# A four-layer graph network on one core: ScalarE's register loads spread over the steps, one 24-column matmul for layer 3's destination logits, and layer 2's one-hot columns read back from memory

## The chip, the cores and the metric

The kernel runs on one core of one Trainium2 chip. The metric is device time in microseconds of the whole program. Before the change three runs gave 5541.88, 5547.80 and 5553.52 us, median 5547.8 us.

## The reference, cut to what matters

There are 6250 nodes with 256 values each and 100000 edges, whose destinations come sorted in the way the kernel walks them. Four layers follow each other, each with a layer norm, a relu and a residual. Layers 2 and 3 are attention over the edges:

```
# layer 2                                             # layer 3
q, k, v = project(x);  ep = ef @ We + be              xp = x @ W;  a_src, a_dst, a_edge = ...   (8 heads)
scores = (q[dst] * (k[src] + ep)).sum(-1) * ew        alpha = leaky_relu(a_src[src] + a_dst[dst] + a_edge)
ex   = exp(scores - segment_max(scores)[dst])         ea   = exp(alpha - segment_max(alpha)[dst])
out  = segment_sum(ex * v[src]) / segment_sum(ex)     out  = segment_sum(ea * xp[src]) / segment_sum(ea)
```

Layer 1 is a plain `segment_sum(h[src] * norm)` over the edges.

## The kernel before, in words

The edges are walked in 832 steps of up to 128 edges (`NS`), each step belonging to one tile of 128 destination nodes. Four steps are a quad, 16 steps (`G`) are a group, and there are 52 groups. Every engine runs its own program over the same ticks, one tick a step, unrolled 32 ticks (`U`) to a loop body; in one tick each engine works on steps that lie a fixed number of ticks back. Engines meet by semaphores alone, and each engine's order within a tick is fixed by the code.

In `attention_edges` (called twice, `e2` with `scored` true for layer 2, `e3` for layer 3) the work of one step is this:

- GpSimd (POOL) issues an indirect DMA that gathers 128 rows of the node table into `got`, a ring of 32 steps (L1068). Before each quad it waits until VectorE has used up the quad that lay there (`s_wgt`).
- TensorE (PE) makes `pq`: in layer 2 the query rows of the 128 edges (a transposed one-hot times `acc`, L1302), in layer 3 the 8 destination logits of each edge, as three matmuls of 8 columns, one for each of three bfloat16 parts of `a_dst` (L1307).
- VectorE (DVE) adds the edge part to the gathered keys (L1237), multiplies by `pq` (L1250) and sums by head (L1255) in layer 2; in layer 3 one addition and a few small operations do for a group (L1101 to L1112). Then a chain of small operations per group finds running maxima over sorted edges (L1118 to L1201), some through PE and back.
- ScalarE (ACT) makes `ex` (L1358) for a group, and in layer 2 turns the one-hot rows read from memory (`selt`) from bfloat16 to float32 (L1348).
- DVE compares an iota with the destination column to make the one-hot columns `sel` of a quad (L1221), and weights the gathered rows by `ex` into `wgt` (L1224). That is the point at which `got` comes free.
- PE adds `sel` times `wgt` to one of four PSUM banks (L1281), 38 ticks after the step's tick (`U + LATE`, `LATE` = 6). In layer 3 it first issues two matmuls on zeros of 248 columns beside the sum in the same bank (`FILL`, L1279), which add nothing.
- ACT copies the finished bank to `acc` (L1369) and writes zeros into the bank that is next (L1334). Which bank and which place is in a table: three register loads of four values each (`offsets`), all three ahead of the first step of every quad. PE's step t needs the zeros of ACT's step t-2.
- Once a group, at tick `LATE`, DVE rescales the bank by `fac` (L1213). It has to wait there until PE has done every step of the group before, and until ACT has cleared.

SyncE (SP) issues the other loads: `selt` for each quad (L1047), the edge part and the flags for each group (L1053 to L1056).

`layer1_edges` is the same walk with a ring of 8 (`R`) and without attention. Beside it the kernel there makes the bfloat16 one-hot columns `selb` (L711), turns them on PE, and stores the rows to `one_hot_rows` in memory, from which layers 2 and 3 read.

Of the kernel before, what the change touches and what calls it, by code (L numbers as in the profile page):

```python
# [19 lines left out]
P = 128  # L20
N, E, D, ED = 6250, 100000, 256, 64
NT = -(-N // P)
# [12 lines left out]
OWN, CLEAR, LAST, SLOT = 0, 32, 64, 96  # L35
CH = P // H
# [6 lines left out]
ROOM = 16 * (P + AW)  # L43
FILL = 2
# [64 lines left out]
def walk_tables(nc, k, src, dst, ew, x, xr):  # L109
    with ExitStack() as c:  # L110
# [56 lines left out]
        with nc.Block() as block:  # L167
# [146 lines left out]
            def _(dve):  # L314
# [51 lines left out]
                own, clear, last, slot = (k.steps[n:n + 1, :] for n in (OWN, CLEAR, LAST, SLOT))  # L366
# [56 lines left out]
def globals_of(nc, c):  # L423
# [22 lines left out]
    k.steps = sb("steps", [P, NS], I32)  # L446
# [189 lines left out]

def layer1_edges(nc, k, table, we, be_row, ef):
# [4 lines left out]
    with ExitStack() as c:  # L642
# [19 lines left out]
        with nc.Block() as block:  # L662
# [11 lines left out]
            def _(sp):  # L674
                def body(it, u):
# [20 lines left out]
                for n in range(2):  # L696
                    sp.wait_ge(s_out[n], 32 * (NG // 2))
                    sp.wait_ge(s_put[n], 16 * (NS // 8))

            @block.vector  # L700
            def _(dve):
                def body(it, u):
# [12 lines left out]
                    if r % 4 == 0 and live(it, r, U, NS):  # L715
                        f, n = it * (U // 4) + r // 4, r // 4 % 2
                        dve.wait_ge(s_row, f + 1)
                        wait(dve, s_put[n], (it * (U // 8) + r // 8) * 16)
# [20 lines left out]
            def _(pe):  # L739
                at = [None]  # L740

                def body(it, u):
                    t = it * U + u
                    if live(it, u, U, NS):
                        if u % 4 == 0:
                            at[0] = offsets(nc, k.steps[OWN:OWN + 1, ds(t, 4)], mybir.EngineType.PE, (BANKS - 1) * 512)
# [3 lines left out]
                        nc.tensor.matmul(banks[:, ds(at[0][u % 4], D)], sel[:, u % 8, :], got[:, u % R, :], start=False,  # L750
# [32 lines left out]
            def _(act):  # L783
# [5 lines left out]
                at = [None, None, None]  # L789

                def body(it, u):
                    s = it * U + u
                    if u % 4 == 0:
                        for n, row in enumerate((LAST, SLOT, CLEAR)):
                            at[n] = offsets(nc, k.steps[row:row + 1, ds(s, 4)], mybir.EngineType.Activation,
                                            (NT - 1) * AW if row == SLOT else (BANKS - 1) * 512)
                    wait(act, s_mm, s)
                    wait(act, s_acc, s)
                    nc.scalar.activation(k.acc[:, ds(at[1][u % 4], D)], banks[:, ds(at[0][u % 4], D)], ACT.Copy  # L799
                                         ).then_inc(s_acc, 1)  # L800
                    act.wait_ge(s_clear, s + BANKS)
                    clear(ds(at[2][u % 4], D))
# [152 lines left out]
def attention_edges(nc, tag, k, table, first, a_dst, room):  # L955
# [4 lines left out]
    U, LAG, LATE = 2 * G, 40, 6  # L960
    FW = G * H
    scored = a_dst is None
    QB = U // 4
# [1018 lines left out]
```

## Time and profile before

| | |
|---|---|
| median of three runs | 5547.8 us |
| profiled execution | 5557.9 us, its span 5556.1 us |
| layer 1's edges | 579 to 1660 us of the span |
| layer 2's edges | 1909 to 3530 us |
| layer 3's edges | 4145 to 5410 us |
| busy over the span | PE 66%, DVE 59%, POOL 52%, PE weight loads 47%, ACT 41% |
| mean granted clock of PE | 0.86 of full |

The three edge walks are 3967 us of the span. The profiled execution stands 10.1 us, 0.2%, above the median of the runs. The page's busy shares mix these walks with dense projections, so each walk has to be read by itself.

### The profile page before, as it was taken

What the parts mean: (1) busy time and instruction counts of PE and PEld (TensorE: products, weight loads), DVE (VectorE), ACT (ScalarE), POOL (GpSimd) and SP (SyncE); (2) the same over time, 40 slices, a digit from 0 to 9 for tenths busy, and PEclk for the clock granted to TensorE, in tenths of its full rate; (3) what the DMA queues carried; (4) which work ended last, traced back from release to release, by engine and by line L of the source; (5) the groups of instructions that cost most, each with busy time, mean ns of one, the idle gap of its engine ahead of it and who ended that gap; (6) DMA issues with size and microseconds to landing.
All of it is one profiled execution on the core that took longest, in us unless ns stands there. A gap on an engine that the chain in (4) does not pass through costs nothing. (4 is left out here: it accounts for less than half of the span.)

```text
span 5556.1 us, 101114 instructions
## 1 busy us (share of the span) xinstructions
PE 3654.7 (66%) x18328; PEld 2616.0 (47%) x18329; DVE 3300.9 (59%) x7103; ACT 2283.5 (41%) x6607; POOL 2913.2 (52%) x2871
## 2 busy tenths in 40 slices
PE   1033677777773877666666667489977777777770
PEld 0022455554552744444444444279964555555540
DVE  6434455555556588888888788362225555555559
ACT  2123445545542134444444444433334444444443
POOL 2143677777760265555555555140017666666646
PEclk9976899999886878888888898699988988888895
DMA  4321556566552465565555556200024444444431
GB/s 128 86 70 59 146 167 170 166 168 169 166 162 77 128 178 163 171 168 163 169 168 168 160 167 169 84 1 0 0 78 127 119 118 117 117 119 120 118 80 46
DMA packets 488061, 687.82 MB, mean 124 GB/s; under 512 B 196723, under 2 KB 361937, under 8 KB 487597
## 3 DMA queue, kind: packets, MB, share of 16 engines
q0 software_dynamic: 154832, 464.50, 30.5%
q1 hardware_dynamic: 333020, 221.40, 13.4%
q14 instruction: 183, 1.49, 0.1%
q8 instruction: 26, 0.43, 0.0%
HBM read 591.76 MB, written 95.43 MB: 124 GB/s over the span
## 5 line engine op out<-in xcount | busy, mean ns | idle before, releaser
L1068 POOL DMA_INDIRECT e_got<-t_kv,srct x832 | 905.6, 1088 | 674.5 <-DVE xr L1224 480.4
L1068 POOL DMA_INDIRECT e_got<-t_xp,srct x832 | 857.2, 1030 | 368.0 <-issue 239.3
L1369 ACT ACTIVATE acc<-e_sum x1664 | 646.5, 389 | 981.6 <-PE e_sum L1281 681.4
L669 POOL DMA_INDIRECT l_got<-t,srct x832 | 823.7, 990 | 253.6 <-PE l_sum L750 133.8
L750 PE MATMUL l_sum<-l_got,l_sel 128*128 128x256 f32 x1664 | 627.7, 467 | 290.6 <-DMA l_got<-t,srct 258.6
L1281 PE MATMUL e_sum<-xr 128*128 128x264 f32 x1664 | 597.4, 467 | 151.1 <-ACT e_sum L1334 110.6
L1334 ACT ACTIVATE e_sum<-e_zeros 128x264 f32 (+1 forms) x1672 | 653.6, 391 | 24.6 <-POOL e_zeros L1064 21.8
L1281 PE MATMUL e_sum<-le_room 128*128 128x264 f32 x1664 | 589.3, 440 | 0.0
L1302 PE MATMUL e_pq<-acc,xr 128*128 x1664 | 534.7, 453 | 72.9 <-DVE xr L1250 62.4
L799 ACT ACTIVATE acc<-l_sum x832 | 318.1, 382 | 539.1 <-PE l_sum L750 508.7
L1279 PE MATMUL e_sum<-e_idle 128*128 128x248 bf16 x1664 | 353.6, 299 | 244.4 <-ACT e_sum L1334 121.4
L750 PEld LDWEIGHTS l_sum<-l_got,l_sel 128*128 128x128 f32 x1664 | 284.0, 213 | 452.0 <-issue 447.9
L1281 PEld LDWEIGHTS e_sum<-xr 128*128 128x128 f32 x1664 | 319.1, 216 | 297.3 <-issue 255.1
L1302 PEld LDWEIGHTS e_pq<-acc,xr 128*128 128x128 f32 x1664 | 361.8, 229 | 204.5 <-issue 141.9
L719 DVE CAST l_turned<-l_pr 128x512 bf16<-128x512 f32 x208 | 143.8, 691 | 333.3 <-PE l_pr L768 308.5
L1063 POOL MEMSET e_idle<- 128x512 bf16 x2 | 1.0, 524 | 637.3 <-POOLq L1758 430.5
L784 ACT ACTIVATE l_sum<-l_zeros 128x256 f32 (+1 forms) x836 | 320.0, 383 | 11.5 <-POOL l_zeros L665 11.4
L1250 DVE TENSOR_TENSOR xr<-xr,e_pq 128x512 f32<-128x512 f32 x416 | 278.7, 676 | 66.8 <-PE e_pq L1302 56.6
L1237 DVE TENSOR_TENSOR xr<-e_got,xr 128x1024 f32<-128x1024 f32 x208 | 253.5, 1219 | 105.0 <-DMA e_got<-t_kv,srct 104.9
L1281 PEld LDWEIGHTS e_sum<-le_room 128*128 128x128 f32 x1664 | 292.7, 220 | 17.3 <-issue 0.3
L1279 PEld LDWEIGHTS e_sum<-e_idle 128*128 128x128 bf16 x1664 | 120.9, 103 | 365.1 <-issue 314.5
L596 PE MATMUL p_pj_t<-ident,p_pj_z 128*128 128x128 f32 x392 | 82.5, 296 | 305.4 <-ACT p_pj_z L569 303.6
(288 smaller groups left out, 6726.2 us busy)
## 6 DMA issues: line engine op xcount, KB each, us to landing
e_selt<-one_hot_rows SPq DMA_DIRECT2D x416, 128.0 KB, 2.9
l_ef<-in_edge_attr_dram SPq DMA_DIRECT2D x832, 32.0 KB
one_hot_rows<-l_turned SPq DMA_DIRECT2D x208, 128.0 KB
l_got<-t,srct POOLq DMA_INDIRECT x832
layer_edge_part<-l_ep SPq DMA_DIRECT2D x52, 256.0 KB
xr<-layer_edge_part SPq DMA_DIRECT2D x52, 256.0 KB, 3.8
e_got<-t_kv,srct POOLq DMA_INDIRECT x832
e_got<-t_xp,srct POOLq DMA_INDIRECT x832
```

Source lines behind the costliest of these rows:

```text
L669: pool.indirect_dma_start(got[:, t % R, :], None, table, bass.IndirectOffsetOnAxis(k.src[:, t:t + 1], 0)).then_inc(s_got[t % R], 16)
L750: nc.tensor.matmul(banks[:, ds(at[0][u % 4], D)], sel[:, u % 8, :], got[:, u % R, :], start=False, stop=True, skip_group_check=True).then_ ...
L784: clear = lambda at: nc.scalar.activation(banks[:, at], zeros[:, :], ACT.Copy).then_inc(s_clear, 1)
L799: nc.scalar.activation(k.acc[:, ds(at[1][u % 4], D)], banks[:, ds(at[0][u % 4], D)], ACT.Copy).then_inc(s_acc, 1)
L1068: pool.indirect_dma_start(got[:, t % U, :], None, table, bass.IndirectOffsetOnAxis(k.src[:, t:t + 1], 0)).then_inc(s_got[t % U // 4], 16)
L1237: nc.vector.tensor_tensor(prod[:, slot % 8:slot % 8 + 4, :].rearrange("p s (h c) -> p s h c", h=H), got[:, slot:slot + 4, 0:D].rearrange(" ...
L1250: nc.vector.tensor_tensor(two, two, pq[:, m * 512:m * 512 + 2 * D], ALU.mult).then_inc(s_mul, 1)
L1279: nc.tensor.matmul(banks[:, ds(own_bank[0][a % 4] + AW, 512 - AW)], idle[:, 0:P], idle[:, 0:512 - AW], start=False, stop=True, skip_group_ ...
L1281: nc.tensor.matmul(banks[:, ds(own_bank[0][a % 4], AW)], sel[:, a % 16, :], wgt[:, a % 16, :], start=False, stop=True, skip_group_check=Tr ...
L1302: last = nc.tensor.matmul(pq[:, 2 * n * D // 2:2 * n * D // 2 + D], one_hot, k.acc[:, ds(tile + AW, D)], start=True, stop=True)
L1334: clear = lambda at: nc.scalar.activation(banks[:, at], zeros[:, :], ACT.Copy).then_inc(s_clear, 1)
L1369: nc.scalar.activation(k.acc[:, ds(at[1][r % 4], AW)], banks[:, ds(at[0][r % 4], AW)], ACT.Copy).then_inc(s_acc, 1)
```

## The change

Seven things change:

1. `Evictions` replaces ACT's three loads at the head of a quad in layers 1, 2 and 3: the bank of the copy is loaded at a quad's first step, the place in `acc` at its second, the bank to clear at its third, between copy and clearing.
2. Layer 3's `a_parts` holds the three parts side by side, so one matmul of 24 columns replaces three of 8. DVE then sums the three parts (a reduction over 128x384 from PSUM) and adds the gathered column: two operations a group in place of one.
3. Layer 3's two matmuls on zeros ahead of each step (`FILL`) are gone.
4. Layer 1 also stores `selb` to `one_hot_columns`, 128 KB a quad, and may not overwrite a buffer before that has landed. In layer 2 SP loads it back, 128 KB a quad, and ACT turns it to float32 into `sel`; DVE's comparison is gone there. Layer 3 keeps it.
5. `LATE` goes from 6 to 8 in both attention layers, `LAG` from 40 to 44, and `fac` has two buffers.
6. Layer 3's scratch tiles move into `xr`, as in layer 2: `xr` (6272 KB) is stored ahead of layer 3's projection and loaded again after its edges.
7. Four more columns of `steps`, set to zero.

```diff
+class Evictions:
+    def __call__(self, nc, s, r, row, begin):
+        back = (r - begin) % 4
+        if back == 0 or self.u0(r) or row not in self.at:
+            back = min(back, s) if isinstance(s, int) else back
+            top = (NT - 1) * AW if row == SLOT else (BANKS - 1) * 512
+            self.at[row] = r - back, offsets(nc, self.k.steps[row:row + 1, ds(s - back, 4)], mybir.EngineType.Activation, top)
+        first, values = self.at[row]
+        return values[r - first]
...
@@ layer1_edges, SyncE and VectorE
+                        sp.dma_start(k.selb_dram.ap()[:, ds(f * (4 * P), 4 * P)],
+                                     selb[:, n, :, :].rearrange("p s c -> p (s c)")).then_inc(s_put[n], 16)
...
                         wait(dve, s_row, f - 1)
+                        wait(dve, s_put[u // 4 % 2], (it * (U // 8) + u // 8) * 32)
...
@@ attention_edges
-    U, LAG, LATE = 2 * G, 40, 6
+    U = 2 * G
+    LATE, RING = 8, 16
+    LAG = -(-(U + LATE + 1) // 4) * 4
...
+                    if scored and (q := quad(it, u, U - 8)):
+                        f, slot, t = q
+                        n = slot // 4 % 4
+                        wait(sp, s_sel, f - 3)
+                        sp.dma_start(selb[:, n, :], k.selb_dram.ap()[:, ds(f * (4 * P), 4 * P)]).then_inc(s_selb[n], 16)
...
                             dve.wait_ge(s_q, b * 8 + 8)
-                            nc.vector.tensor_tensor(per_step(lg[:, par, :]), last_cols(par),
-                                                    per_step(pq[:, par * 512:par * 512 + FW]), ALU.add).then_inc(s_stat, 1)
+                            nc.vector.tensor_reduce(
+                                per_step(lg[:, par, :]),
+                                pq[:, par * 512:par * 512 + 3 * FW].rearrange("p (s m h) -> p s h m", m=3, h=H), AX.X,
+                                ALU.add).then_inc(s_stat, 1)
+                            own(b, "parts")
+                            nc.vector.tensor_tensor(per_step(lg[:, par, :]), per_step(lg[:, par, :]), last_cols(par),
+                                                    ALU.add).then_inc(s_stat, 1)
...
-                    if g := group(it, u, LATE, 2):
+                    if g := group(it, u, LATE % G, 2 + LATE // G):
...
-                        wait(dve, s_mm, t - 12)
-                        nc.vector.tensor_tensor(
-                            sel[:, slot % 16:slot % 16 + 4, :], k.iota[:, :].unsqueeze(1).to_broadcast([P, 4, P]),
-                            k.drel[:, ds(t, 4)].unsqueeze(2).to_broadcast([P, 4, P]), ALU.is_equal)
+                        wait(dve, s_mm, t + 4 - RING)
+                        if not scored:
+                            nc.vector.tensor_tensor(
+                                sel[:, slot % RING:slot % RING + 4, :], k.iota[:, :].unsqueeze(1).to_broadcast([P, 4, P]),
+                                k.drel[:, ds(t, 4)].unsqueeze(2).to_broadcast([P, 4, P]), ALU.is_equal)
...
+                        if a % 4 == 0 and scored:
+                            pe.wait_ge(s_sel, it * QB + a // 4 + 1)
                         pe.wait_ge(s_wgt, it * QB + a // 4 + 1)
...
-                        for n in range(FILL if not scored else 0):
-                            nc.tensor.matmul(banks[:, ds(own_bank[0][a % 4] + AW, 512 - AW)], idle[:, 0:P],
-                                             idle[:, 0:512 - AW], start=False, stop=True, skip_group_check=True)
...
-                                    for part_ in range(3):
-                                        last = nc.tensor.matmul(pq[:, o:o + H], one_hot,
-                                                                a_dst[:, ds(tile * H + part_ * (NT * H), H)],
-                                                                start=(part_ == 0), stop=(part_ == 2))
+                                    o = slot // G * 512 + (slot % G + n) * 3 * H
+                                    last = nc.tensor.matmul(pq[:, o:o + 3 * H], one_hot, a_dst[:, ds(tile * (3 * H), 3 * H)],
+                                                            start=True, stop=True)
...
+                    if scored and (q := quad(it, u, U + 1)):
+                        f, slot, t = q
+                        n = slot // 4 % 4
+                        act.wait_ge(s_selb[n], 16 * (it * 2 + (u - U - 1) // G + 1))
+                        wait(act, s_mm, t + 4 - RING)
+                        nc.scalar.activation(sel[:, slot % RING:slot % RING + 4, :].rearrange("p s c -> p (s c)"),
+                                             selb[:, n, :], ACT.Copy).then_inc(s_sel, 1)
...
-                        if r % 4 == 0 or u == 0:
-                            for n, row in enumerate((LAST, SLOT, CLEAR)):
-                                at[n] = offsets(nc, k.steps[row:row + 1, ds(s - r % 4, 4)], mybir.EngineType.Activation,
-                                                (NT - 1) * AW if row == SLOT else (BANKS - 1) * 512)
+                        last, slot = at(nc, s, r, LAST, 0), at(nc, s, r, SLOT, 1)
                         wait(act, s_mm, s)
                         wait(act, s_acc, s)
-                        nc.scalar.activation(k.acc[:, ds(at[1][r % 4], AW)], banks[:, ds(at[0][r % 4], AW)], ACT.Copy
-                                             ).then_inc(s_acc, 1)
+                        nc.scalar.activation(k.acc[:, ds(slot, AW)], banks[:, ds(last, AW)], ACT.Copy).then_inc(s_acc, 1)
+                        clean = at(nc, s, r, CLEAR, 2)
                         act.wait_ge(s_clear, s + BANKS)
-                        clear(ds(at[2][r % 4], AW))
+                        clear(ds(clean, AW))
...
@@ gnn_kernel
+                        sp.dma_start(k.x_dram.ap(), xrv).then_inc(s_keep3, 16)
...
-            load(nc, "ld5", [(b3[:, :], spread(bias3)), (g3[:, :], spread(gamma3)), (be3[:, :], spread(beta3))])
+            load(nc, "ld5", [(xrv, k.x_dram.ap()), (b3[:, :], spread(bias3)), (g3[:, :], spread(gamma3)), (be3[:, :], spread(beta3))])
```

ACT in layer 2's loop body, one whole quad of evictions, before the change (`acc<-e_sum` is the copy, `e_sum<-e_zeros` the clearing, ISA a wait, TENSOR_LOAD the register load):

```order
L1348 ACTIVATE xr<-e_selt 128x512
L631 ISA
L631 TENSOR_LOAD steps
L631 ISA
L631 TENSOR_LOAD steps
L631 ISA
L631 TENSOR_LOAD steps
L1369 ISA
L1369 ACTIVATE acc<-e_sum 128x264
L1371 REGISTER_ALU
L1334 ISA
L1334 ACTIVATE e_sum<-e_zeros 128x264
```

The same place of ACT's program after it; the zeros now lie in `xr`, and `xr<-e_selb` is the new copy of the one-hot columns:

```order
L1372 ACTIVATE xr<-e_selb 128x512
L631 ISA
L631 TENSOR_LOAD steps
L1398 ISA
L1398 ACTIVATE acc<-e_sum 128x264
L1400 REGISTER_ALU
L1358 ISA
L1358 ACTIVATE e_sum<-xr 128x264
L631 ISA
L631 TENSOR_LOAD steps
L1398 ISA
L1398 ACTIVATE acc<-e_sum 128x264
```

The number of loads is the same; at most one now stands between two instructions of the chain of copies and clearings, and one copy of 128x512 a quad has come in.

PE in layer 3's loop body, from one step's sum to the next, before the change:

```order
L1279 MATMUL e_sum<-e_idle 128x248 x2
L1281 ISA
L1281 MATMUL e_sum<-le_room 128x264
L1307 ISA
L1307 MATMUL e_pq<-a_parts,e_selt 128x8
L1307 ISA
L1307 MATMUL e_pq<-a_parts,e_selt 128x8
L1307 ISA
L1307 MATMUL e_pq<-a_parts,e_selt 128x8
```

And after it:

```order
L1307 ISA
L1307 MATMUL e_sum<-xr 128x264
L1332 ISA
L1332 MATMUL e_pq<-a_parts,e_selt 128x24
L1332 ISA
L1332 MATMUL e_pq<-a_parts,e_selt 128x24
```

The two matmuls on zeros are gone, and the two edge steps that stand there take two matmuls where they took six.

## Rows read from the trace of the kernel before

**Rows 1.** Windows: us, busy of PE, PEld, DVE, ACT, POOL; clock, DMA, GB/s.

```profile
579.00:1660.00 1081.00, 802.88 (x3744) 559.93 (x3744) 557.25 (x1245) 541.04 (x1668) 823.38 (x832) 0.90 0.60 167
1909.00:3530.00 1621.00, 1114.19 (x3744) 736.99 (x3744) 1331.70 (x2288) 686.60 (x1982) 905.61 (x832) 0.85 0.58 165
4145.00:5410.00 1265.00, 941.62 (x6240) 639.57 (x6240) 658.40 (x1612) 571.25 (x1774) 857.24 (x832) 0.88 0.43 116
```

**Rows 2.** POOL's waits: 700 to 1500, 2100 to 3400, 4200 to 5300 us.

```profile
POOL l_got L669 <- PE l_sum L750: 100.8, 331, 0.3
POOL e_got L1068 <- DVE xr L1224: 415.8, 169, 5.8
POOL e_got L1068 <- DVE le_room L1224: 122.7, 43, 5.0
```

**Rows 3.** Timeline of POOL in layer 2: first and last of one quad's four gathers.

```profile
2706.44 0.95 POOL L1068 DMA_INDIRECT e_got<-t_kv,srct  x1 [2.26 <-DVE xr L1224]
...
2711.00 0.95 POOL L1068 DMA_INDIRECT e_got<-t_kv,srct  x1 [0.30 <-issue]
```

**Rows 4.** Timeline of DVE and SP in layer 2, same stretch.

```profile
2704.92 1.25 DVE L1224 TENSOR_TENSOR xr<-e_got,e_ex 128x1056 f32<-128x1056 f32 x1
2715.94 1.29 DVE L1237 TENSOR_TENSOR xr<-e_got,xr 128x1024 f32<-128x1024 f32 x1 [1.49 <-DMA e_got<-t_kv,srct]
2711.81 0.33 SPq L1053 DMA_DIRECT2D xr<-layer_edge_part  x1
```

**Rows 5.** DVE's waits from 2100 to 3400 us (total, times, longest).

```profile
DVE xr L1237 <- DMA e_got<-t_kv,srct: 70.2, 60, 2.0
DVE xr L1221 <- ACT e_ex L1358: 51.1, 21, 3.1
DVE xr L1250 <- PE e_pq L1302: 50.8, 43, 1.9
```

**Rows 6.** Groups of lines, whole span: count, busy, mean ns, idle before.

```profile
L1068 POOL DMA_INDIRECT e_got<-t_xp,srct x832 | 857.2, 1030 | 368.0 <-issue 239.3 <-DVE le_room L1224 128.8
L1281 PE MATMUL e_sum<-le_room 128*128 128x264 f32 x1664 | 589.3, 440 | 0.0
L1279 PE MATMUL e_sum<-e_idle 128*128 128x248 bf16 x1664 | 353.6, 299 | 244.4 <-ACT e_sum L1334 121.4 <-issue 80.8 <-DVE e_sum L1213 38.3
L1307 PE MATMUL e_pq<-a_parts,e_selt 128*128 x2496 | 188.9, 172 | 10.4 <-DMA e_selt<-one_hot_rows 8.7 <-issue 1.4
L1221 DVE TENSOR_TENSOR xr<-iota,drel 128x512 f32<-128x512 f32 x208 | 141.2, 679 | 56.0 <-ACT e_ex L1358 56.0
L1348 ACT ACTIVATE xr<-e_selt 128x512 f32<-128x512 bf16 x208 | 129.6, 623 | 29.3 <-PE e_pq L1302 26.3 <-DMA e_selt<-one_hot_rows 2.9
L1255 DVE TENSOR_REDUCE e_lg<-xr 128x32 f32<-128x1024 f32 x208 | 251.0, 1207 | 0.2
```

**Rows 7.** DVE's waits from 4200 to 5300 us.

```profile
DVE e_sum L1213 <- PE e_sum L1281: 163.7, 20, 8.3
DVE e_sum L1213 <- ACT e_sum L1334: 127.4, 26, 7.8
```

**Rows 8.** Timeline in layer 3: a sum at half clock, ACT behind loads, a sum at full clock.

```profile
4801.96 1.09 PE L1281 MATMUL e_sum<-le_room 128*128 128x264 f32 x2
4811.31 0.39 ACT L1369 ACTIVATE acc<-e_sum  x1 [1.29 <-issue]
4812.34 0.61 PE L1281 MATMUL e_sum<-le_room 128*128 128x264 f32 x2
```

**Rows 9.** Windows in layer 3 around one rescaling.

```profile
4795.00:4804.00 9.00, 7.27 (x33) 4.67 (x33) 1.22 (x2) 4.56 (x14) 5.52 (x6) 0.51 0.42 114
4806.00:4815.00 9.00, 7.18 (x54) 5.01 (x53) 7.07 (x22) 3.97 (x12) 6.21 (x6) 1.00 0.32 90
```

**Rows 10.** Timeline of SP after layer 2's edges: the reload and the next load.

```profile
3530.06 0.33 SPq L1401 DMA_DIRECT2D xr<-rows_kept  x1
3549.37 0.39 SPq L1401 DMA_DIRECT2D wot<-in_L_gnn_Wo_dram  x1
```

More of the change, by code:

```diff
@@ L35 @@
 OWN, CLEAR, LAST, SLOT = 0, 32, 64, 96
+IN_PE = 4
 CH = P // H
@@ L365, in _ @@
                 bank = lambda row: nc.vector.tensor_scalar(row, row, BANKS - 1, 9, ALU.bitwise_and, ALU.logical_shift_left)
-                own, clear, last, slot = (k.steps[n:n + 1, :] for n in (OWN, CLEAR, LAST, SLOT))
+                v(nc.vector.memset(k.steps[:, NS:NS + 4], 0))
+                own, clear, last, slot = (k.steps[n:n + 1, 0:NS] for n in (OWN, CLEAR, LAST, SLOT))
                 v(nc.vector.tensor_scalar(own, all_j[OWN:OWN + 1, :], 0.0, None, ALU.add))
@@ L445, in globals_of @@
     k.src = sb("srct", [P, NS], I32)
-    k.steps = sb("steps", [P, NS], I32)
+    k.steps = sb("steps", [P, NS + 4], I32)
     walk = sb("walk", [P, NS], I32)
@@ L975, in attention_edges @@
         got = sb("got", [P, U, first + AW])
-        sel = part_of_room(16, P)
-        wgt = part_of_room(16, AW)
+        sel = part_of_room(RING, P)
+        wgt = part_of_room(RING, AW)
         if scored:
             prod, ep, tr = part_of_room(8, D), part_of_room(2, G * C), part_of_room(2, 4 * P)
+            part, run, mx, zeros = part_of_room(2 * P), part_of_room(P), part_of_room(P), part_of_room(AW)
+            lg, ex = part_of_room(2, FW), part_of_room(2, FW)
+            selb = sb("selb", [P, 4, 4 * P], BF16)
         else:
             ae = sb("ae", [P, 2, FW])
+            part, run, mx, zeros = sb("part", [P, 2 * P]), sb("run", [P, P]), sb("mx", [P, P]), sb("zeros", [P, AW])
+            lg, ex = sb("lg", [P, 2, FW]), sb("ex", [P, 2, FW])
         selt = sb("selt", [P, 4, 4 * P], BF16)
-        idle = sb("idle", [P, 512], BF16)
         flags = sb("flags", [P, 2, RW])
-        lg = sb("lg", [P, 2, FW])
-        ex = sb("ex", [P, 2, FW])
-        part = sb("part", [P, 2 * P])
-        run = sb("run", [P, P])
-        mx = sb("mx", [P, P])
         cols = sb("cols", [P, 4, G])
@@ L998, in attention_edges @@
         sel0 = sb("sel0", [H, P])
-        fac = sb("fac", [P, H])
-        zeros = sb("zeros", [P, AW])
+        fac = sb("fac", [P, 2, H])
         ps = lambda name, w=512: c.enter_context(nc.psum_tensor(f"{tag}_{name}", [P, w], F32))
@@ L1005, in attention_edges @@
         s_selt = [sem(f"sselt{n}") for n in range(4)]
+        s_selb, s_sel = [sem(f"sselb{n}") for n in range(4)] if scored else None, sem("ssel")
         s_key, s_mul, s_dot = sem("skey"), sem("smul"), sem("sdot")
@@ L1009, in attention_edges @@
         s_init = sem("sinit")
-        STATS = (["weighted"] if scored else ["add_src", "add_edge", "ones", "leaky"]) + [
+        STATS = (["weighted"] if scored else ["parts", "add_src", "add_edge", "ones", "leaky"]) + [
             "cols_f", "mask", "scan", "scan_b", "cols", "heads", "carry", "chain", "chain_b", "sel0", "ini", "init", "run",
@@ L1062, in _ @@
             def _(pool):
-                nc.gpsimd.memset(idle[:, :], 0.0).then_inc(s_zero, 1)
                 nc.gpsimd.memset(zeros[:, :], 0.0).then_inc(s_zero, 1)
@@ L1939, in _ @@
                         dve.wait_ge(s_w, KT)
+                with nc.Block() as block:
+                    @block.sync
+                    def _(sp):
+                        sp.dma_start(k.x_dram.ap(), xrv).then_inc(s_keep3, 16)
                 row_stats(nc, "p16", k, None)
```

79 lines of the change are left out of this document (41 added, 38 removed).

## The prediction

> **What bounds the kernel now.** The page's busy shares average over stages, so I read windows first [rows 1]. Three edge walks of 52 groups each make up 3967 us of the span, and the change touches all three and little else. For each the question is who waits for whom, which the waits answer, and the timeline says how long one turn is.
>
> Layer 1 is bound by POOL's own rate. POOL is busy 823.4 us for 832 gathers, 0.990 each, and its idle time before a gather is never above 0.3 us [rows 1, 2]: that 0.30 is its fixed step from one gather to the next. 832 x (0.990 + 0.30) = 1073 us, and the window is 1081.
>
> Layer 2 runs 1621 us, 31.2 us a group, with DVE 82% busy [rows 1]. DVE is the fullest engine, yet it is not alone. In 1300 us POOL waited for DVE's release 169 times [rows 2], and 676 gathers lie in that stretch, so it waited before every quad. One turn: the weighting ends at 2704.92 + 1.25 = 2706.17, four gathers are issued from 2706.44 to 2711.95, and DVE needs them at 2715.94, having waited 1.49 us for their landing, 3.99 us after the last issue [rows 3, 4]. That is a closed loop of 9.77 us from release to use, in which DVE's work lies beside the gathers. DVE waited in this way at 60 of 169 quads, at 21 for `ex` from ACT, and 43 times for `pq` from PE [rows 5].
>
> Layer 3 runs 1265 us; its gathers alone would take POOL 832 x (1.030 + 0.30) = 1107. They are held up once a group: POOL waited 122.7 us in 43 waits of 1100 us, up to 5.0, for a quad that DVE released late [rows 2]. DVE has only 658 of 1265 us of work [rows 1]; it was late because it sat at the rescaling, 163.7 us for PE and 127.4 us for ACT in the 1100 us, up to 8.3 at once [rows 7]. So PE and ACT set the pace: PE with its matmuls on zeros, ACT among others with three loads at a quad's head, after which the copy stands 1.29 us behind them [rows 8].
>
> **Layer 1, part by part.** Spreading the loads moves work on ACT, which has 540 of 1081 us of work [rows 1] and on which POOL does not wait. I cost it at 0; the cover is POOL's rate. The extra store is 128 KB a quad, 32 KB a step, beside the 167 GB/s x 1.3 us = 217 KB a step that move now, so the DMA share goes from 0.60 to some 0.69. POOL's step does not change by that. Bounds: 0, and if gathers rose to layer 3's mean of 1.030 [rows 1], 832 x 0.04 = 33 us. I take 0, since layer 3 has the longer gathers at the lower DMA share (0.43), which speaks against load as their cause.
>
> **Layer 2.** DVE loses 208 comparisons of 679 ns, 141 us [rows 6]. All of it would come back if DVE's work alone made the period. Where a wait ends DVE's idle time instead, the time freed turns into more of that wait. I take off 60/169 = 36% for landing, which leaves 91 us; 21/169 = 12% for `ex`, which leaves 74; and half of the 43/169 for `pq`, since half of the multiplies' waits follow a wait for `ex` already counted, which leaves some 65. The new load puts 512 KB more a group on the queues. SP issues the group's loads in a burst (2711.81, [rows 4]) just when a quad is landing, the one quad with 3.99. At full rate (167 / 0.59 = 283 GB/s) 512 KB are 1.85 us a group, of which I let a quarter fall on that landing: 0.45 x 52 = 23 us back. ACT gets four copies of 623 ns a group [rows 6]; its work rises from 13.2 to 15.7 us a group, with four times 1.3 us of loads to 21 of 31. It fits, but at the loop's head, where ACT is behind, the copy stands ahead of clearings that PE waits for. I cost that at 0.5 us in every second group, 13 us. `LATE` 8 lets PE be two steps further behind before DVE stands at the rescaling; the waits there are small in this layer, so I credit 10 to 15 us. Sum: -65 + 23 + 13 - 14 = about -45. Bounds: -141 - 15 = -156 if every comparison counts, and +30 if the whole 1.85 us a group falls on the path and nothing but the first 65 is won.
>
> By "DMA: Bandwidth & Descriptors", section "Issuing engines are not separate DMA queues", of the Trainium skill, the loads that SP issues run on the same 16 DMA engines as POOL's gathers and interleave with them. The trace agrees in that the quad that lands beside the burst took 3.99 us.
>
> **Layer 3.** Gone are 1664 matmuls on zeros, 353.6 us of PE's busy time, and two thirds of 188.9 us of logits [rows 6], partly overlapped with others (PE's merged busy time is 941.6). A group of PE sheds some 5 to 6 us. The loads on ACT stay as many, but the 1.29 us in one place becomes three times about 0.43. `LATE` 8 lets DVE release one more quad and start the group's chain before it sits at the rescaling: tick 6's weighting now stands before the wait, and the chain's first operations with it. Added on DVE: a reduction of 384 elements, by the 1207 ns for 1024 [rows 6] some 0.5 us, and an addition of 0.3, in place of 0.37: 0.45 x 52 = 23 us, on an engine that is idle for 600, so 0 on the path. With that POOL's rate becomes the limit: 1107 us against the 857 + 368 = 1225 that the gathers take now with their idle time [rows 6], -118 at most. I do not take it all. Gathers will overlap more of DVE's work, 0.01 x 832 = 8 us, and I leave 0.6 us a group, 31 us, for a POOL that is still held up now and then. That gives -80, from 23.6 to 22.0 us a group. Bounds: -118 and, below, a loss.
>
> The clock is the risk. The row of 9 us with clock 0.51, half speed, shows sums of 1.09 us, that with 1.00 sums of 0.61 [rows 8, 9]. Without the zeros PE's busy time in layer 3 falls from 942 to between 462 (all that goes taken off) and 652 (589.3 and a third of 188.9) and its small matmuls, 40 to 60% of some 1150 us. Layers 1 and 2 have no such filling: they are busy 74% and 69% and were granted 0.90 and 0.85 [rows 1]. I expect about 0.80, and PE's turn (16 sums at 0.85, logits 2, small ones 2) at 18 of 22 us.
>
> "TensorE: Matmul & The Clock Gate", section "What's actually happening", of the Trainium skill says that the slow clock is the default and that activity releases it, which speaks against taking the filling out; by it layer 3 would be the cold rival below.
>
> **The rest.** The reload of `xr` takes 3530.06 to 3549.37, 19.3 us [rows 10]; the three loads that stand there now take about 5 of their own, behind it: +15. The store before lies beside 80 us of projection, whose own stores share its queue: +2. The memory of zeros for `idle` and the four columns: below 1 us.
>
> Sum: 0 - 45 - 80 + 15 + 2 = -108 us on the profiled execution's 5557.9, so 5450; the median stands 10 us lower, so 5440.
>
> **The rivals.**
> - *A, the forecast*: layer 2 gains in part, layer 3 comes to rest near POOL's rate. 5440, own range 5400 to 5480. Chance 55%.
> - *B, layer 2 gives nearly all of it.* For it: DVE is at 82% and its waits are only 16%. Then layer 2 -130, layer 3 -100: 5547.8 - 230 + 17 = 5335. Against: the loop of 9.77 us holds no comparison that can shorten it. 17%.
> - *C, layer 2 gives nothing*, the freed time going into landing, `pq` and `ex`: 5547.8 - 80 + 17 = 5485. For it: POOL waits before each of its quads. 15%.
> - *D, PE goes cold in layer 3.* 16 sums with their weights at 1.3, 8 pairs of logits at 0.35, the small ones at double, and DVE's answers between them: some 26.5 us a group against 23.6, +150 us; with layer 2 and the reload 5547.8 + 150 - 45 + 17 = 5670. It decides from 24.1 us a group on, where +28 eats layer 2's gain. For it: the filling was 38% of PE's busy time there. Against: layers 1 and 2. 9%.
> - *E, the new traffic slows layer 1*, +33: 5473. For it, only the DMA share of 0.69. 4%.
>
> **How the numbers follow.** About 0.2% (11 us) is what a measurement of this kernel tells from no change. A, B, C and E are faster by more; D is slower; a middle course between C and D could land within. Faster 0.87, same 0.03, slower 0.10. The range takes in most of A, C and E and reaches towards B: 5345 to 5500.
>
> **What the changed profile would show.** Layer 1's gathers still never wait above 0.3 us, its window within 10 us of 1081. In layer 2 DVE's busy time falls by 141 us, its wait for landing at L1237's successor rises from 70 us per 1300, and the window is near 1575. In layer 3 POOL's waits for DVE fall from 123 to below 50 us per 1100, DVE's wait at the rescaling shrinks from 6 to below 2 us a group, and the clock is 0.75 to 0.85. A clock below 0.7 with PE above 80% busy is D. I would be wrong if layer 2's landing is not what DVE waits for once it has less to do, or if layer 3's chain of PE and ACT is longer than 22 us a group without the filling.

## The result and the profile after

The changed kernel takes 5496.4 us (median of 4 runs, 5495.1 to 5507.2), the kernel before 5545.8 beside it (5541.9 to 5553.5): a ratio of 0.9913, 95% interval 0.9896 to 0.9931. That is 49 us faster, on the side that was predicted and inside the range of 5345 to 5500, but less than half of the 108 us that the sum had. The profiled executions differ by 60.4 us of span (5556.1 and 5495.7).

The windows of the three walks after, as in [rows 1], with layer 1 first:

```profile
570.00:1676.00 1106.00, 790.11 (x3722) 582.72 (x3722) 559.72 (x1240) 543.50 (x1657) 813.11 (x832) 0.85 0.67 187
1930.00:3494.00 1564.00, 1095.91 (x3744) 757.68 (x3744) 1205.55 (x2080) 794.88 (x2190) 902.19 (x832) 0.84 0.64 188
4114.00:5335.00 1221.00, 856.19 (x2912) 511.31 (x2912) 683.72 (x1664) 581.55 (x1772) 876.27 (x832) 0.71 0.43 120
```

Layer 1, costed at nothing, grew by 31 us from its first gather to its last copy (1081 to 1112; the window shown ends 6 us before that copy). Layer 2 shrank by 57 (1621 to 1564), layer 3 by 44 (1265 to 1221). What lies behind layer 3's last copy grew by 14 us (146.6 to 160.7 to the end of the span), which is the reload of `xr`, costed at 15.

Layer 1's window holds the surprise. Here are its waits from 700 to 1500 us (engine, line waited for and releaser: us in total, times, longest). In [rows 2] POOL waited 0.3 us at most:

```profile
PE l_sum L769 <- ACT l_sum L803: 224.7, 239, 2.7
ACT l_sum L803 <- issue: 176.6, 169, 1.8
POOL l_got L684 <- PE l_sum L769: 103.1, 236, 1.8
```

Read from the bottom up: POOL now waits for PE, PE for ACT's clearing, and the clearing for "issue", which is nothing that the profile shows as work. What stands between ACT's copy and its clearing in the program is one of the loads that were spread. ACT's register loads all come from one helper's line; here before and after (duration in ns, minimum/median/maximum, then first and last start):

```profile
L631 ACTq TENSOR_LOAD <-steps x2022: 309/479/917, 579.7 to 5406.3; - x184
```

```profile
L631 ACTq TENSOR_LOAD <-steps x2078: 316/918/1916, 570.4 to 5332.8; - x189
```

The count is nearly the same and the median is doubled. Before, all loads but one (0.92 us) took less than 0.6 us; after, 680 do, one in three, and the other 1398 take over 0.8. One quad's three loads after, in layer 3 (LAST, SLOT, CLEAR), and the clearing that stands behind the third:

```profile
L631 ACTq TENSOR_LOAD <-steps x1: 487/487/487, 4810.6 to 4810.6; - x1
...
L631 ACTq TENSOR_LOAD <-steps x1: 912/912/912, 4811.5 to 4811.5; - x1
...
L631 ACTq TENSOR_LOAD <-steps x1: 1087/1087/1087, 4813.3 to 4813.3; - x1
```

```profile
4814.58 0.39 ACT L1358 ACTIVATE e_sum<-e_zeros 128x264 f32 x1 [0.97 <-issue]
```

Before, the batch ahead of the copy in [rows 8] read 0.49, 0.31 and 0.48 us, 1.28 in all beside 1.29 of idle time; now it is 2.49:

```profile
L631 ACTq TENSOR_LOAD <-steps x1: 486/486/486, 4809.6 to 4809.6; - x1
L631 ACTq TENSOR_LOAD <-steps x1: 311/311/311, 4810.2 to 4810.2; - x1
L631 ACTq TENSOR_LOAD <-steps x1: 479/479/479, 4810.6 to 4810.6; - x1
```

Two things could make a load slow: that an ACTIVATE stands right ahead of it (theory A below), or something about the load itself.

Two more groups of waits after, layer 2 from 2100 to 3400 us and layer 3 from 4200 to 5300, for [rows 2, 5, 7]:

```profile
POOL e_got L1089 <- DVE xr L1251: 368.4, 154, 4.4
DVE xr L1277 <- PE e_pq L1328: 93.1, 50, 2.8
DVE xr L1264 <- DMA e_got<-t_kv,srct: 81.8, 50, 2.9
DVE xr L1251 <- ACT xr L1390: 63.6, 31, 3.7
```

```profile
PE e_sum L1307 <- ACT e_sum L1358: 295.5, 277, 3.0
DVE e_sum L1239 <- ACT e_sum L1358: 160.2, 49, 4.4
POOL e_got L1089 <- DVE xr L1251: 60.5, 44, 3.6
```

In both layers more of the waiting is for ACT than the prediction had.

### The profile page after: what moved, and what is told of

It reads as the page before. It is cut to its first block and busy times, and to the rows that moved or that the text cites. A ratio compares the mean times of both kernels' runs of the same rounds, so it can differ in the third digit from the quotient of the medians.

```text
span 5495.7 us, 93652 instructions
## 1 busy us (share of the span) xinstructions
PE 3542.7 (64%) x15000; PEld 2534.7 (46%) x15001; DVE 3206.3 (58%) x6948; ACT 2410.8 (44%) x6815; POOL 2918.3 (53%) x2869
## 5 line engine op out<-in xcount | busy, mean ns | idle before, releaser
L1307 PE MATMUL e_sum<-xr 128*128 128x264 f32 x3328 | 1356.6, 523 | 628.6 <-ACT e_sum L1358 503.9
L1307 PEld LDWEIGHTS e_sum<-xr 128*128 128x128 f32 x3328 | 688.2, 239 | 915.4 <-issue 841.9
L1089 POOL DMA_INDIRECT e_got<-t_xp,srct x832 | 876.6, 1054 | 300.7 <-issue 240.3
L769 PE MATMUL l_sum<-l_got,l_sel 128*128 128x256 f32 x1664 | 644.1, 481 | 330.0 <-ACT l_sum L803 299.3
L769 PEld LDWEIGHTS l_sum<-l_got,l_sel 128*128 128x128 f32 x1664 | 310.3, 229 | 447.0 <-issue 440.4
L1358 ACT ACTIVATE e_sum<-e_zeros 128x264 f32 (+1 forms) x836 | 326.2, 390 | 235.0 <-issue 228.0
L1358 ACT ACTIVATE e_sum<-xr 128x264 f32 (+1 forms) x836 | 326.7, 391 | 144.7 <-issue 129.9
L1264 DVE TENSOR_TENSOR xr<-e_got,xr 128x1024 f32<-128x1024 f32 x208 | 253.6, 1219 | 114.1 <-DMA e_got<-t_kv,srct 113.5
L1251 DVE TENSOR_TENSOR xr<-e_got,xr 128x1056 f32<-128x1056 f32 x208 | 259.3, 1247 | 68.9 <-ACT xr L1390 67.4
L1251 DVE TENSOR_TENSOR xr<-e_got,e_ex 128x1056 f32<-128x1056 f32 x208 | 260.3, 1252 | 0.0
L1282 DVE TENSOR_REDUCE xr<-xr 128x32 f32<-128x1024 f32 x208 | 251.3, 1208 | 0.2
```

The costliest lines, as they stand in the source:

```text
L769: nc.tensor.matmul(banks[:, ds(at[0][u % IN_PE], D)], sel[:, u % 8, :], got[:, u % R, :], start=False, stop=True, skip_group_check=True).t ...
L1089: pool.indirect_dma_start(got[:, t % U, :], None, table, bass.IndirectOffsetOnAxis(k.src[:, t:t + 1], 0)).then_inc(s_got[t % U // 4], 16)
L1251: nc.vector.tensor_tensor(wgt[:, slot % RING:slot % RING + 4, :].rearrange("p s (h c) -> p s h c", h=H), got[:, slot:slot + 4, first:].rea ...
L1264: nc.vector.tensor_tensor(prod[:, slot % 8:slot % 8 + 4, :].rearrange("p s (h c) -> p s h c", h=H), got[:, slot:slot + 4, 0:D].rearrange(" ...
L1307: nc.tensor.matmul(banks[:, ds(own_bank[0][a % IN_PE], AW)], sel[:, a % RING, :], wgt[:, a % RING, :], start=False, stop=True, skip_group_ ...
L1358: clear = lambda at: nc.scalar.activation(banks[:, at], zeros[:, :], ACT.Copy).then_inc(s_clear, 1)
```

## Experiments

All are compared with runs of the kernel before on the same chip (5547 to 5552 us). "Walk" is the time from the start of a layer's first gather to the start of its last copy; "layer 1's gathers" runs from the start of the first to the start of the last. Both come from the trace of one execution.

**Loads together.** The changed kernel, in which the helper fetches the three rows at once at a quad's head:

```
-        back = (r - begin) % 4
+        back = r % 4
+        if row == LAST and (back == 0 or self.u0(r)):
+            for one in (LAST, SLOT, CLEAR):
+                self.at[one] = r - back, offsets(... ds(s - back, 4) ...)
```

> The changed kernel, with ScalarE's three register loads (LAST, SLOT, CLEAR) issued one behind the other at the head of each quad again, in all three walks. Nothing else differs. Theory A (a register load that stands right behind an ACTIVATE waits for it: in the changed kernel's trace 0.49, 0.92 and 1.09 us for the three of a quad against 0.49, 0.31 and 0.48 in one place before, some 1.2 us more of ScalarE a quad): layer 1's window comes back from 1102 to about 1076 us, layer 2's goes from 1514 to 1470 to 1500, layer 3's from 1176 to 1100 to 1150, and the whole to 5370 to 5450 us; the median register load falls from 918 to about 480 ns. Theory B (the added store of one_hot_columns slows layer 1's gathers, the lower granted clock without the fill holds layer 3, and the loads are no worse spread than together): the time stays at 5490 to 5505 us and layer 1's window at about 1102.

5401.2 us, ratio 0.9734 (0.9721 to 0.9747), 95 us faster than with the loads spread. Layer 1's gathers take 1085 us from first to last (1102 spread), layer 2's walk 1500 (1563), layer 3's 1190 (1221). Against theory B: where and how the loads are issued is the cost. Layer 1 does not return wholly to 1076, so 9 us there have another cause.

**Spreading alone**, in the kernel before:

> The kernel before, with only ScalarE's register loads spread over the steps as in the changed kernel (steps made 4 columns wider for it). Theory A: slower; layer 1's window from 1076 to about 1100 us, layers 2 and 3 each 5 to 60 us longer, the whole 5575 to 5680 us. Theory B: within 10 us of the kernel before, 5546.

5663.8 us, ratio 1.0204 (1.0190 to 1.0218). The part that I costed at nothing costs 114 us by itself: layer 1 +18, layer 2's walk +85, layer 3's +5, which with LATE 6 already waited at the rescaling [rows 7].

**The second store alone**, in the kernel before:

```
+                        sp.dma_start(k.selb_dram.ap()[:, ds(f * (4 * P), 4 * P)], selb[:, n, ...]).then_inc(s_put[n], 16)
```

> The kernel before, with only layer 1's second store (one_hot_columns, 4 steps of 128 bf16 a partition, never read). Theory A: the store lies in the shade of the gathers, layer 1's window within 5 us of 1076 and the whole within 10 us of 5546. Theory B: layer 1's window about 1100 us, the whole about 5570.

5573.3 us, ratio 1.0037 (1.0023 to 1.0050). The whole is theory B's 5570, but layer 1 lies between the two: its gathers take 1090 us, +14. The group of gathers says why (busy, mean ns, then idle before; with the store, then before):

```profile
L669 POOL DMA_INDIRECT l_got<-t,srct x832 | 837.8, 1007 | 253.6 <-issue 164.3 <-PE l_sum L753 89.3
L669 POOL DMA_INDIRECT l_got<-t,srct x832 | 823.7, 990 | 253.6 <-PE l_sum L750 133.8 <-issue 119.8
```

The idle time is the same, 253.6 us. So 832 gathers grew by 17 ns each. "DMA: Bandwidth & Descriptors", section "Issuing engines are not separate DMA queues", of the Trainium skill says that all engines' transfers share the 16 DMA engines; the trace agrees in so far as POOL's gathers grew when SP's store was added. The whole rose by more, 23 us; the other 9 lie in the walk of layer 3 and in between, and I can't give them a cause.

**The columns compared again**, with the loads together (no store, no load, no copy; the comparison back on VectorE):

> The kernel with the loads together, and layer 2's one-hot columns compared on VectorE again: no second store in layer 1, no load and no copy on ScalarE in layer 2; the ring, LATE 8, and layer 3's edits stay. The difference to the kernel with the loads together is the worth of loading the columns. My prediction's sum had 45 us for layer 2 of which 65 net of idle time were the comparison's, 23 the landing's and 13 ScalarE's copy: by it this one is 40 to 60 us slower than the kernel with the loads together, nearly all in layer 2's window. The rival that layer 2's part gives nothing (the wait moves to ScalarE's copy or the landing) has it within 10 us, with layer 2's window as long or shorter than the other's.

5403.3 us, ratio 0.9736 (0.9721 to 0.9751): no difference. Layer 2's walk is 1527 us here against 1500 with the columns loaded, so these win 27 us in layer 2; but layer 1 is 11 us shorter without the store, and the medians show nothing of the rest (the two profiled spans are 15 us apart, 5399.9 and 5385.2). And layer 2's walk is 93 us shorter than before with VectorE doing all its comparisons, which my sum has no term for but LATE's 14.

**LATE 6** in that kernel, and **two factor buffers alone** in the kernel before:

```
-    LATE, RING = 8, 16
+    LATE, RING = 6, 16
```

> The kernel with the loads together and the comparison on VectorE (5403 us; windows of the walks 1074, 1484 and 1151 us), with LATE 6 in place of 8, so LAG 40 in place of 44. Theory L (LATE is what made layer 2 94 us shorter than before though VectorE works as much as before: the walk of a group's factor round the engines had two ticks too few, and is now off the path): layer 2's window goes back to 1560 to 1580 us, layer 3's to 1160 to 1190, the whole to 5480 to 5510. Theory F (it is the two buffers of the factor, whose wait on the rescaling before is gone from TensorE's queue): layer 2's stays within 15 us of 1484, the whole within 20 us of 5403. My prediction had LATE at 14 us in layer 2 and 8 us in layer 3, which would be 5425.

> The kernel before, with only the factor in two buffers: TensorE's last small matmul of a group waits for VectorE's read of the factor of the group before, not for the rescaling of the bank. Theory L: within 10 us of 5550, layer 2's window within 10 us of 1578. Theory F: layer 2's window falls to 1490 to 1540 us, the whole to 5460 to 5510.

5534.9 us (ratio 0.9976, 0.9962 to 0.9991) and 5543.8 us (0.9993, 0.9984 to 1.0003). With LATE 6 layer 2's walk is back at 1614 us and layer 3's at 1240. LATE is worth 131 us, the second buffer nothing. (The first text says that the prediction had LATE at 8 us in layer 3; it gave it no price of its own there.)

**Fill back**, and **three destination matmuls back**, in the kernel with the loads together:

```
+                        for n in range(2 if not scored else 0):
+                            nc.tensor.matmul(banks[:, ... 512 - AW)], idle[:, 0:P], idle[:, 0:512 - AW], ...)
```

> The kernel with the loads together (5401 us; layer 3's window 1151 us at a granted clock of about 0.71), with the two idle matmuls of 248 columns ahead of each weighted matmul back in layer 3. By my prediction the fill held TensorE as the bound of layer 3 (1224 before): with it the window goes back to 1190 to 1230 us and the clock to 0.85 or more, the whole to 5440 to 5480 us. The rival that layer 3's gain is that of LATE and of the destination matmuls, and the fill hides behind GpSimd's gathers: within 10 us of 5401. The rival that the lower clock costs more than the fill did: faster than 5401.

> The kernel with the loads together, in layer 3 with three matmuls of 8 columns for a step's destination logits in place of one of 24 (same columns of the bank, same reduction). 4992 more matmuls less 3328... that is 2 more for each of 1664 half-pair steps, 3328 weight loads in all. By the prediction GpSimd's gathers are the limit of layer 3 and TensorE has room without the fill (692 of 950 us busy): within 15 us of 5401. If TensorE's queue at the lower clock (0.71) is the bound, two more matmuls a step at some 0.15 us each are 250 us of TensorE's time in 832 steps, and layer 3's window grows by 30 to 150 us: 5430 to 5550.

5398.0 us (0.9721, 0.9697 to 0.9744) and 5400.2 us (0.9727, 0.9706 to 0.9748), against 5401.2. (The second text's counts are muddled: 832 steps with two more matmuls are 1664 more.) Neither shows a cost in the medians. In the single profiled executions layer 3's walk is 1198 and 1206 us against 1190, so a cost of some 10 us is not excluded. Windows of 4150 to 5100 us in the kernel with the loads together, with fill, and with three matmuls:

```profile
4150.00:5100.00 950.00, 692.13 (x2399) 438.37 (x2398) 562.79 (x1364) 457.41 (x1456) 741.63 (x685) 0.71 0.47 127
```

```profile
4150.00:5100.00 950.00, 677.12 (x3743) 444.91 (x3741) 561.94 (x1363) 450.19 (x1442) 742.53 (x682) 0.87 0.45 126
```

```profile
4150.00:5100.00 950.00, 753.12 (x3736) 493.49 (x3734) 559.64 (x1359) 453.98 (x1437) 744.34 (x676) 0.71 0.45 125
```

The fill raises the granted clock from 0.71 to 0.87. With 1344 more matmuls recorded PE is busy 15 us less, its others at the higher clock: taking out the fill saved PE no time. By "TensorE: Matmul & The Clock Gate", section "What's actually happening", of the Trainium skill, the throttled clock is the default and activity releases it; the two clocks agree.

**LATE 8 alone**, in the kernel before:

```
-    U, LAG, LATE = 2 * G, 40, 6
+    U, LAG, LATE = 2 * G, 44, 8
```

> The kernel before with one number changed, LATE 8 for 6 (and LAG 44 for 40, which goes with it). Fill, three destination matmuls, one factor buffer and the comparison on VectorE stay. Theory L: LATE carries nearly all that the kernel with the loads together gains, since taking it back cost 131 us (5535 against 5403): 5410 to 5440 us, layer 2's window 1480 to 1500 and layer 3's 1150 to 1175. Rival: LATE pays only together with the second factor buffer or without the fill, and alone gives less than half: 5480 to 5550.

5385.6 us, ratio 0.9702 (0.9687 to 0.9717). One number gives 161 us, more than the whole change and 16 us more than the change with its loads together. Layer 2's walk is 1534 us (1620 before), layer 3's 1191 (1264). Its waits from 2100 to 3400 us and from 4100 to 5200:

```profile
DVE xr L1237 <- DMA e_got<-t_kv,srct: 90.3, 52, 2.5
ACT e_ex L1358 <- DVE e_lg L1196: 48.1, 45, 2.5
...
DVE xr L1250 <- PE e_pq L1302: 22.4, 19, 1.9
```

```profile
POOL e_got L1068 <- issue: 241.0, 791, 0.3
DVE e_lg L1101 <- DMA e_got<-t_xp,srct: 226.5, 46, 7.3
...
DVE e_sum L1213 <- PE e_sum L1281: 13.8, 14, 2.7
...
POOL e_got L1068 <- DVE le_room L1224: 1.3, 1, 1.3
DVE e_sum L1213 <- ACT e_sum L1334: 0.5, 1, 0.5
```

In layer 2 VectorE's wait for `ex` (51.1 us in [rows 5]) is gone, that for `pq` is less than half, and its small wait at the rescaling, 27.0 us before, is gone too; the waits for landing (70.2 to 90.3) and for the small matmul that L1145 reads (0.2 to 31.3) take part of that back. ACT now waits for VectorE ahead of `ex`; in the kernel before, from 2100 to 3250 us, it was late by itself, 4.1 us in every second group:

```profile
ACT e_ex L1358 <- issue: 78.7, 19, 4.9
DVE e_sum L1213 <- PE e_sum L1281: 27.0, 35, 1.3
```

(The second line is the rescaling before, from 2100 to 3400 us.) In layer 3 the rescaling's 291 us of [rows 7] are 14, and POOL waits once for VectorE where it waited 43 times. POOL is the limit at 832 x (1.079 + 0.305) = 1151 us, the time from its first gather to its last.

**Where the loads stand.** LAST starts at steps divisible by 4, SLOT one further, CLEAR two further, and only LAST stayed at 0.49 us. So two readings of the same rows: the ACTIVATE ahead (theory A), or the place in the row where the four values start (rival M). Two versions of the changed kernel's helper:

```
 CLEAR behind the copy, all at even places
+        back = r % 4
 all three together, one step later
+        back = (r - 1) % 4
+        if row == LAST and (back == 0 or ...): load LAST, SLOT, CLEAR from ds(s - back, 4)
```

> The changed kernel, with LAST and SLOT loaded one behind the other at the head of each quad and CLEAR in the same step behind the copy, all three at steps divisible by 4. Theory A (a load that has an ACTIVATE just ahead of it waits for it): the CLEAR loads take 0.9 to 1.1 us, LAST 0.49 and SLOT 0.31, and the time lies about half way between loads together and spread, 5430 to 5470 us. Rival M (what costs is where the four values start: SLOT's began at a step of remainder 1 and CLEAR's at remainder 2, LAST's at remainder 0, and only LAST's stayed at 0.49 us): all three loads take 0.31 to 0.49 us, and the time is 5390 to 5415.

> The changed kernel, with all three loads together, but one step later in the quad (from steps of remainder 1, so four values that start 4 bytes behind a multiple of 16). Theory A: 0.49, 0.31 and 0.48 us as in the kernel with the loads together, 5390 to 5415 us. Rival M: each of the three takes 0.9 to 1.1 us, some 3 us a quad, and the time is as long as the changed kernel's or longer, 5490 to 5600 us.

5397.5 us (0.9732, 0.9717 to 0.9747) and 6237.0 us (1.1244, 1.1226 to 1.1261). The rows of the loads, first and second, and below one quad's three of the second:

```profile
L631 ACTq TENSOR_LOAD <-steps x2022: 309/481/720, 571.1 to 5229.1; - x184
```

```profile
L631 ACTq TENSOR_LOAD <-steps x2106: 314/1082/2081, 571.2 to 6065.2; - x192
```

```profile
L631 ACTq TENSOR_LOAD <-steps x1: 1095/1095/1095, 5010.4 to 5010.4; - x1
...
L631 ACTq TENSOR_LOAD <-steps x1: 918/918/918, 5011.6 to 5011.6; - x1
...
L631 ACTq TENSOR_LOAD <-steps x1: 1085/1085/1085, 5012.6 to 5012.6; - x1
```

The first kernel's CLEAR load, behind the copy:

```profile
L631 ACTq TENSOR_LOAD <-steps x1: 485/485/485, 4817.5 to 4817.5; - x1
```

Theory A falls, though the time of the loads together lay in its range. A load behind a copy takes 0.48 us when its four values start at a step divisible by 4, and three loads that stand together take 1.1, 0.9 and 1.1 when they don't: +0.6 us each. That kernel is 836 us slower than with the same batch one step earlier, far above the 5490 to 5600 us that rival M gave: M has the cause, and its size was forecast much too low.

**Spread, but from even places**: SLOT and CLEAR still load at remainders 1 and 2, but the whole next quad.

```
+        if back == begin and begin:
+            self.ahead[row] = r - back + 4, load(s - back + 4)
```

> The changed kernel with its loads still spread over the steps (LAST at remainder 0, SLOT at 1, CLEAR at 2), but each loads the four values of a whole quad (SLOT and CLEAR those of the next one), so that every load starts at a step divisible by 4. Theory M (only where the four values start costs): loads take 0.31 to 0.49 us, the time is that of loads together, 5385 to 5415 us. Theory A (the place behind an ACTIVATE costs too, and the kernel with CLEAR behind the copy was only lucky): 5440 to 5496. If spreading itself pays: below 5385.

5402.2 us, ratio 0.9721 (0.9697 to 0.9745), as with the loads together (5401.2), and the median load is 482 ns. Spreading itself shows neither cost nor gain in the medians (layer 2's walk 1502 us against 1500, layer 3's 1210 against 1190 in one execution each).

**LATE further, and with the columns.**

> The kernel with the loads together with LATE 10 in place of 8 (the ring of 16 steps stays). If LATE's worth goes on beyond 8: 5 to 60 us faster than 5401. If 8 was enough to take ScalarE's and TensorE's work off the path (VectorE now waits for landings most, 80 of 1150 us in layer 2, and GpSimd for nothing in layer 3): within 10 us of 5401. If the ring gets too short, VectorE waits for TensorE's matmuls before it writes weights: slower by 10 to 60 us.

> The kernel before with LATE 7 (LAG stays 40). If LATE's worth is slack, ticks by which the group's factor may be late, this one lies between LATE 6 (5547) and LATE 8 (5386): 5430 to 5500. If it is the even place of the quads (at LATE 8 TensorE's quads begin with the loop body, at 6 they don't, at 7 ScalarE's do), LATE 7 stays at 5530 to 5560, or with ScalarE's even place as good, at 5380 to 5400.

> The kernel before with LATE 9 (LAG 44). LATE 10 in the kernel with the loads together was 37 us slower than 8, all in layer 2. If slack ran out of use at 8 and the ring's room shrinks from there: between, 5386 to 5425. If 8 is good only for its even place (TensorE's quads begin with the loop body): 5430 to 5560.

> The kernel before with LATE 8 and, on top, layer 2's one-hot columns loaded and copied by ScalarE as in the changed kernel (with the second store in layer 1); no spreading, no edit of layer 3, no borrowed room, so no store and reload of rows. From the windows: with LATE 8 alone layer 2's is 1490 us, and with the columns loaded and the loads together 1458 to 1466, but layer 1's goes from 1072 to 1085 by the store. So 5386 - 25 to 30 + 13 = 5365 to 5380 us if the parts add up; 5386 or more if they don't.

| kernel | LATE | us | walk of layer 2 | of layer 3 |
|---|---|---|---|---|
| before | 6 | 5547 | 1620 | 1264 |
| before | 7 | 5423 (0.9767, 0.9752 to 0.9782) | 1564 | 1190 |
| before | 8 | 5386 (0.9702, 0.9687 to 0.9717) | 1534 | 1191 |
| before | 9 | 5578 (1.0043, 1.0026 to 1.0060) | 1581 | 1332 |
| loads together | 8 | 5401 (0.9734, 0.9721 to 0.9747) | 1500 | 1190 |
| loads together | 10 | 5438 (0.9808, 0.9795 to 0.9821) | 1554 | 1191 |
| before, columns loaded | 8 | 5385 (0.9696, 0.9679 to 0.9713) | 1517 | 1189 |

From 6 to 8 it looks like slack; 9 looks like neither of my two readings. Its layer 3 waits from 4250 to 5150 us:

```profile
DVE e_fac L1201 <- PE e_px L1329: 135.6, 36, 4.0
DVE e_part L1130 <- PE e_pb L1313: 117.9, 35, 3.8
...
DVE le_room L1221 <- ACT e_ex L1358: 43.6, 18, 3.2
```

```profile
ACT e_ex L1358 <- issue: 55.6, 18, 3.6
PE e_sum L1279 <- ACT e_sum L1334: 178.9, 57, 5.2
```

VectorE waits once a group for the transposed logits and once for the factor, two small matmuls behind PE's sums. It did so before as well, but for 16.0 and 64.0 us in the same stretch; now it is 117.9 and 135.6. In every second group it also waits for `ex`, which ACT starts 3.1 us late at the head of the loop body. PE's sums in turn wait 178.9 us for ACT's clearings, against 60.1 with LATE 8, which suggests that the delay comes by way of ACT. Layer 2's 47 us more than with LATE 8 are not explained. Why layer 3 loses at 9, and not at 10, I did not settle: 10 was run in another kernel (no fill, one destination matmul, columns loaded), where layer 2 alone grew, by 54 us. The columns on top of LATE 8 are again worth nothing net (layer 2 -17, layer 1 +13), so the fastest of all is the kernel before with LATE 8, with or without them.

## Why the prediction went wrong, point by point

- **"Spreading the loads moves work on ACT ... I cost it at 0", and "the 1.29 us in one place becomes three times about 0.43": failed, and this ate the gain.** The three are 0.49, 0.91 and 1.09 us, 2.49 instead of 1.28. From the kernel with the loads together to the spread one, layer 1's gathers and the two walks grow by 17 + 63 + 31 = 111 us, the medians by 95. I took the duration from loads that all start at steps divisible by 4 [rows 8] and gave it to loads that don't; of 2022 loads before, one took as long (0.92 us), and I set no upper bound on it. Nor did POOL's rate cover ACT in layer 1: a quad has 5.16 us of it, and ACT's eight ACTIVATEs, some 0.3 apart, with 2.5 us of loads fill all but 0.3 of it, which leaves next to nothing for waiting on PE's sums.
- **"`LATE` 8 ... I credit 10 to 15 us" in layer 2, and no price of its own in layer 3: mis-sized by far.** Alone it took 86 us from layer 2's walk and 73 from layer 3's. The step that failed read VectorE's wait at the rescaling, rightly called it small in layer 2 (27.0 us in 1300), and priced LATE by it alone. But LATE also moves ACT's and PE's evictions against everything else in the body: `ex` was 4.1 us late in every second group for "issue" before, and with LATE 8 alone it is not, nor does VectorE wait for it. Why that delay of ACT goes is not shown. It is not LATE 8 as such. With the loads together and the columns loaded, at the same LATE, the delay is there in layer 2 (L1391 is `ex`, L1252 the weighting; from 2100 to 3400 us):

```profile
ACT xr L1391 <- issue: 65.0, 21, 3.9
DVE xr L1252 <- ACT xr L1391: 36.3, 21, 2.5
```

- **Layer 2's columns, -65 + 23 + 13 = -29: right in size, in the wrong place on balance.** Loaded columns won 27 us of the walk; the store took 11 back in layer 1. The wait for landing rose as forecast (70.2 to 81.8 us), and VectorE's work fell by 126 (141 forecast). The shares taken off do not follow one rule: 36% and 12% come off 141, the last eighth off what was left; all three off 141 would leave 56 and not 65. The forecast of layer 2, -45, and the measured -57 agree by chance: -93 with neither loaded columns nor spreading (LATE alone -86), -27 for the columns, +63 for the loads.
- **Layer 3, -80: the size is nearly right without the loads (-75), the cause is not.** LATE alone gives -73. On top of it the fill, one matmul for three and the second factor give nothing. With LATE 6 those three together gave 24. PE is rid of 3328 matmuls (6240 to 2912) but runs the rest at a lower clock, 0.71 where I had 0.75 to 0.85, so its busy time fell only from 942 to 856 us, outside the 462 to 652 that I gave. POOL's limit is 1151 us, not 1107: its gathers went from 1030 to 1080 ns.
- **Layer 1's store, bounds 0 and +33, taken at 0:** +14 alone, by 17 ns a gather. My argument, that layer 3 has longer gathers at a lower DMA share, was no argument against a smaller effect.
- **The reload +15:** right, +14; it is also the difference of span between LATE 8 alone (5385.6) and all but the columns and the spreading (5399.9).
- **Rivals.** The time lies nearest to C (5485), but C's reason is false, layer 2 did gain. D did not come: PE is 70% busy at 0.71. E came in part. None of them had the thing that happened: ACT as the bound of layer 1. Of the signs that I named, layer 1's two did not come (waits of up to 1.8 us, walk +31), the rescaling's wait fell to 3.3 us a group and not below 2, POOL's wait to 60 and not below 50.

## What to carry to other kernels

When a change moves an operation, ask what else moves with it: here the addresses of three loads, and that doubled what they cost. A lag between engines in a software pipeline is worth a sweep by itself before anything is built on it, at every value, since 7 and 8 gained 129 and 161 us and 9 lost 26. And a bundle of edits is priced by undoing one at a time: here one carried the gain, one lost most of it, the borrowed room cost 14 us and the others came to nothing.

## What the hardware showed that I had not expected

- A load of four registers on ACT from a row of 32-bit values took 0.31 to 0.49 us here, with few exceptions, when the first value's index was divisible by 4, and mostly 0.9 to 1.1 us (up to 2.1) when it was 1 or 2 more, together or spread. Index 3 was not tried, nor were other engines.
- At the head of ACT's 32-step body, ahead of `ex`, 3 to 4 us can go by for nothing that the profile shows: 19 times 4.1 us in layer 2 before, 18 times 3.1 us in layer 3 with LATE 9. It is no fixed price of the loop: in layer 3 before and in layer 2 with LATE 8 alone no `ex` stands behind such a wait. What decides it is not shown.
- Idle matmuls, 1344 in 950 us, left PE's busy time lower than without them, 677 against 692 us, by the clock of 0.87 against 0.71.
